# Four graph layers on eight cores: inputs landed in place, degrees and counts taken by TensorE instead of GpSimd sums

## What was changed

**Landing in place.** `A_raw` is laid over `A_lo`, `slab_raw` over `slab`, `W_raw` over `W_lo` and `xT_raw` over `Q_lo`. A DMA writes the raw chunk where its low part will stand, ScalarE copies the high part out of it, and VectorE subtracts in place. The slots `spare`, `stage_more`, `w_stage`, `y0` and nearly all waits of SP are gone.

**No sums.** `P_hi` gets two more columns of ones behind the 256 of each tile (`with_ones`), so that the matmuls with `P_hi` as the moving operand have 258 columns and leave degrees (in `L0`) and counts (in `T`) in column 256. `L0` and `T` therefore take one bank for each tile and not one for two. The node weights come from `ht` times two columns with the high and low part of `w` (L667): 4 matmuls of 2 columns for each of the 16 steps of `Z`.

**Normalisation on VectorE.** The last step of `x1` and `x2` moves from GpSimd to VectorE (`apply`, L1016). GpSimd's first work is the row step of layer L2.

**Order.** All of `XW` now runs ahead of `L0`. The marks `H` are made in 8 instructions of 1024 columns and not 16 of 512. `ht` has 10 places and not 3. The diagonal blocks come as an input of their own (`diag`) and are loaded again to take the identity back. The L3 weights are split on VectorE much later (in the `x3` stage), the others behind the `x1` stage.

```diff
         def _(sp):
-                if h == 0 and m >= SLOTS:
-                    sp.wait_ge(xt_split.sem, xt_split.at(m - SLOTS))
-                elif h == 1:
-                    sp.wait_ge(adj_split.sem, adj_split.at((0, m)))
-                    sp.wait_ge(adj_summed.sem, adj_summed.at((0, m)))
+            for q in range(1, 4):
+                load_xT(q)
+            load_weight(W_L0 + 1)
+            for h, m in ADJ:
+                sp.dma_start(adj_chunk(A_raw, h, m), adjT[...]).then_inc(adjT_full[h, m], 16)
...
+            sp.wait_ge(bank_done.sem, bank_done.at(U_LABELS[-1]))
+            apart(sp)
+            for h in range(2):
+                sp.dma_start(diagonal(A_raw, h), quad(diag[:, HALF * h:HALF * (h + 1)])).then_inc(diag_back, 16)
...
         def _(pe):
+            def neighbours(t, m, signal=None):
+                nc.tensor.matmul(o[:, 0:F + 2], A_hi[:, a:a + P], with_ones(m), start=m == 0, stop=False, skip_group_check=True)
+                nc.tensor.matmul(o[:, 0:F], A_hi[:, a:a + P], tiles_of(P_lo, m), start=False, stop=False, skip_group_check=True)
+                mm = nc.tensor.matmul(o[:, 0:F + 2], A_lo[:, a:a + P], with_ones(m), start=False, stop=last, skip_group_check=True)
...
-            for h in range(2):
-                for g in (2 * h, 2 * h + 1):
-                    support(("XW", g), Q_hi, Q_lo, lambda f: wpair(W_L0 + 1, f))
+            for g in PAIRS:
+                support(("XW", g), Q_hi, Q_lo, lambda f: wpair(W_L0 + 1, f))
...
+                    for i in range(4):
+                        mm = nc.tensor.matmul(psum(("dn", h, 0))[:, 2 * i:2 * i + 2], ht_slot(c)[:, P * i:P * (i + 1)], w_cols[:, 2 * e:2 * e + 2],
+                                              start=(e == 0 and i == 0), stop=(e == NT - 1), skip_group_check=True)
...
         def _(dve):
+            def apply(norm, srcs):
+                dve.wait_ge(rstd_ready.sem, rstd_ready.at(norm))
+                i = stat_slot(norm)
+                for k, (t, src) in enumerate(zip(norm[1], srcs)):
+                    ins = nc.vector.tensor_scalar(tile_(xres, t), src, mv[:, 2 * (i + k):2 * (i + k) + 1], rstd[:, i + k:i + k + 1], ALU.subtract, ALU.mult)
+                ins.then_inc(norm_ready.sem, norm_ready.one(norm))
...
+            for n in range(4, NT):
+                make_h(n)
+            for i in (W_L2A, W_L2A + 1):
+                split_weight(i)
+            for c in HT_ORDER[:HT_AHEAD - NT // 2]:
+                make_ht(c)
+            for i in range(3):
+                u_split(i)
...
         def _(pool):
-            for h, m in ADJ:
-                sum_adj(h, m)
-            add_identity(0)
-            x1(NORMS[0])
-            x1(NORMS[1])
-            add_identity(1)
-            x1(NORMS[2])
-            for k in range(WEIGHED_FIRST):
-                weigh(k)
-            for g in PAIRS:
-                apply_tiles(("x2", (2 * g, 2 * g + 1)))
-                for k in WEIGHED_WITH[g]:
-                    weigh(k)
```

More of the change, by code:

```diff
@@ L40 @@
 W_BETA = [W_L2B, W_L2B + 1]
-W_THEN = [i for i in range(2, WCH) if i not in W_BETA]
-W_ORDER = [W_L0, W_L0 + 1] + W_THEN + W_BETA
-W_PLACE = dict(zip(W_ORDER, [0, 1] + list(range(NT // 2, NT // 2 + NT))))
+W_ORDER = [W_L0, W_L0 + 1, W_L1, *W_BETA, W_L2A, W_L2A + 1, W_L3, W_L3 + 1, W_L3 + 2]
 T_LAG, Y_LAG = 3, 4
@@ L102, in job_labels @@
     job(*(("S0", g) for g in PAIRS))
-    job(("XW", 0), ("XW", 1), ("L0", 0), ("L0", 1), ("deg", 0), ("beta", 0))
-    job(("XW", 2), ("XW", 3))
-    taken += [("L0", 2), ("L0", 3), ("deg", 1)]
-    ended += [("L0", 2), ("deg", 1), ("L0", 3)]
+    job(*(("XW", g) for g in PAIRS))
+    job(*(("L0", t) for t in range(NT)))
+    job(("beta", 0))
     taken += [*U_LABELS[:4], ("L1", 0), ("L1", 1)]
@@ L169, in read_labels @@
 def read_labels():
-    out = [("deg", 0)] + [("L0", t) for t in range(4)] + [("beta", 0), ("deg", 1)] + [("L0", t) for t in range(4, NT)]
+    out = [("L0", t) for t in range(NT)] + [("beta", 0)]
     out += [("L1", t) for t in range(NT)]
+    out.append(("dn", 0, 0))
     for s in range(STEPS):
+        if s == EARLY_H:
+            out.append(("dn", 1, 0))
         if s < NT:
@@ L189, with build @@
 LAST_NORMS = [("x4", (t,)) for t in LAST]
-def build(nc, x, xT, adj, adjT, weights, rows, cols, eye, out):
+def build(nc, x, xT, adj, adjT, diag, weights, rows, cols, eye, out):
     ctx = ExitStack()
@@ L249, in build @@
         warm = sb("warm", 1)
-        bank = [ctx.enter_context(nc.psum_tensor("bank%d" % i, [P, HALF], F32)) for i in range(8)]
+        banks = ctx.enter_context(nc.psum_tensor("banks", [P, 8 * HALF], F32))
         R_hi, R_lo, S_hi, S_lo = (slab[:, i * NT * F:(i + 1) * NT * F] for i in range(4))
@@ new lines, in _ @@
+            for g in PAIRS:
+                support(("XW", g), Q_hi, Q_lo, lambda f: wpair(W_L0 + 1, f))
+            for t in range(4):
+                open_bank(("L0", t))
+            pe.wait_ge(const_made, 3)
+            for m in range(NT):
+                if m % 2 == 0:
+                    pe.wait_ge(split_ready.sem, split_ready.at(("S0", m // 2)))
+                pe.wait_ge(adj_split.sem, adj_split.at((0, m)))
+                for t in range(4):
+                    neighbours(t, m)
@@ L861, in x2 @@
+            for k in (1, 2):
+                root_degrees(k)
+                root(NORMS[k])
+                x1_hi(NORMS[k])
+            diag_hi_part(1)
+            for i in W_ORDER[W_ORDER.index(W_BETA[0]):]:
+                split_weight(i)
             def x2(g):
@@ L1291, in rows_sum @@
+            for f in range(FC):
+                lo_job(("Z", 0, f), fmajor(P_hi, 0, f), fmajor(P_lo, 0, f))
+            weights_of_nodes(0)
             def rows_sum(t):
@@ L1395, in _ @@
             x3_invert(1)
+            for i in range(W_L3, W_L3 + 3):
+                split_weight(i)
             x3_lo(0)
@@ L1573, in of_core @@
             "adjT": adj[b].T,
+            "diag": np.concatenate([adj[b, P * t:P * (t + 1), P * t:P * (t + 1)].T for t in range(NT)], axis=1),
+            "cols": np.concatenate([cols, adj[b, 0].reshape(NT, P).T], axis=1),
         }
@@ L1578 @@
     nc = bacc.Bacc("TRN2", target_bir_lowering=False, num_devices=B)
-    names = ("x", "xT", "adj", "adjT", "weights", "rows", "cols", "eye")
+    names = ("x", "xT", "adj", "adjT", "diag", "weights", "rows", "cols", "eye")
     aps = [nc.dram_tensor(k + "_dram", in_maps[0][k + "_dram"].shape, F32, kind="ExternalInput").ap() for k in names]
```

754 lines of the change are left out of this document (326 added, 428 removed).

## The program it belongs to

```python
# L0: mean aggregation
deg = adj.sum(-1)
x = norm(x + relu(concat(x, adj @ x / max(deg, eps)) @ W.T))
# L1: symmetric normalisation
Ah = adj + I;  dh = rsqrt(Ah.sum(-1))
x = norm(x + relu(dh * (Ah @ (dh * x)) @ K + bias))
# L2: two hypergraph convolutions, H = (adj != 0), w = adj[0]
#   conv(x, W, b) = Dn * (H @ (Be * (H.T @ (x @ W.T)))) + b
#   Be = 1 / H.sum(0),  Dn = 1 / (H @ w) where that is above 0
x = norm(x + conv(layer_norm(relu(conv(x, W1, b1))), W2, b2) + x)
# L3: three graph convolutions with relu between them
x = norm(x + A @ (relu(A @ (relu(A @ (x @ W1) + b1) @ W2) + b2) @ W3) + b3)
```

## The kernel as it stood

| | |
|---|---|
| median of three runs | 281.61 us |
| the same runs, lowest and highest | 281.47, 281.81 us |
| span of the profiled execution, slowest core | 280.0 us |
| spans of the eight cores | 277.5 to 280.0 us |
| busy PE, DVE, ACT, POOL | 252.2, 182.6, 103.2, 90.8 us |
| moved by DMA | 15.69 MB |

### Profiler output for the unedited kernel

How to read it: one execution, slowest core, us unless ns; L and a number is a source line. 1 busy time by engine, 2 the same in 40 slices (tenths; PEclk the granted TensorE clock), 3 DMA queues, 4 the chain that set the end, 5 groups by cost and what they waited for, 6 DMA issues and landing times.

```text
span 280.0 us, 4283 instructions; the slowest of 8 cores (277.5 to 280.0 us)
## 1 busy us (share of the span) xinstructions
PE 252.2 (90%) x1608; PEld 231.0 (82%) x1608; DVE 182.6 (65%) x409; ACT 103.2 (37%) x235; POOL 90.8 (32%) x90
## 2 busy tenths in 40 slices
PE   3599974898898798799999999999999999999993
PEld 3599973887578697688889999998888988899993
DVE  2379999878899998777798608797604511132434
ACT  4385237618463336341355312311205712140000
POOL 0079991050874687600123312022740000000120
PEclk9999996699999799799999999999999999999999
DMA  6999992400048500000000000000000000000112
GB/s 154 218 225 265 298 250 101 138 0 2 0 107 163 146 1 0 2 0 0 0 4 0 2 1 2 0 2 0 0 0 2 0 0 2 0 0 2 39 40 75
DMA packets 9653, 15.69 MB, mean 56 GB/s; under 512 B 1056, under 2 KB 3744, under 8 KB 9632
## 3 DMA queue, kind: packets, MB, share of 16 engines
q1 hardware_dynamic: 9632, 15.41, 20.9%
HBM read 14.36 MB, written 1.05 MB: 55 GB/s over the span
## 4 chain that ended last, share of the span: by engine, by line
PE 57%; DVE 27%; ACT 4%; DMA 4%; issue 3%; POOL 2%; SPq 1%; DVEq 0%; POOLq 0%; ACTq 0%
PE bank L492 51%; PE bank L681 5%; DVE A_lo L989 5%; DVE slab L1001 4%; DVE P_lo L979 4%; DMA spare<-adjT_dram 4%; DVE stats L1033 2%; POOL xres L1465 2%; DVE W_lo L1084 2%; DVE y L1140 2%; DVE Q_lo L981 1%; PE bank L657 1%; ACT y L824 1%; DVE ytmp L1192 1%; DVE y L1118 1%
## 5 line engine op out<-in xcount | busy, mean ns | idle before, releaser
L1465 POOL TENSOR_SCALAR xres<-ytmp,negm,rstd 128x256 f32<-128x256 f32 x22 | 14.5, 668 | 89.7 <-DVE rstd L1057 89.7
L492 PE MATMUL bank<-A_hi,slab 128*128 128x512 f32 x128 | 39.7, 389 | 0.0
L492 PE MATMUL bank<-P_hi,slab 128*128 128x256 f32 x128 | 32.8, 294 | 3.5 <-DVE P_lo L979 3.5
L492 PE MATMUL bank<-P_lo,slab 128*128 128x256 f32 x128 | 32.4, 290 | 0.0
L492 PEld LDWEIGHTS bank<-P_hi,slab 128*128 128x128 f32 x128 | 25.6, 200 | 4.2 <-issue 4.2
L492 PE MATMUL bank<-W_hi,Q_hi 128*128 128x256 f32 x64 | 21.8, 341 | 7.4 <-DVE Q_lo L1092 4.5
L492 PEld LDWEIGHTS bank<-A_hi,slab 128*128 128x128 f32 x128 | 24.0, 188 | 4.9
L492 PE MATMUL bank<-P_hi,A_hi 128*128 128x256 f32 x64 | 20.2, 316 | 6.4 <-DVE A_lo L989 6.4
L492 PEld LDWEIGHTS bank<-P_lo,slab 128*128 128x128 f32 x128 | 25.7, 201 | 0.0
L770 ACT ACTIVATE std<-mv,eps 128x2 f32<-128x2 f32 (+2 forms) x24 | 7.1, 297 | 49.6 <-DVE mv L1043 49.6
L492 PE MATMUL bank<-A_lo,slab 128*128 128x512 f32 x64 | 24.9, 389 | 0.0
(11 more groups left out here) (157 smaller groups left out, 719.8 us busy)
## 6 DMA issues: line engine op xcount, KB each, us to landing
stage<-adj_dram SPq DMA_DIRECT2D x13, 256.0 KB, 3.9
w_stage<-weights_dram SPq DMA_DIRECT2D x9, 256.0 KB, 9.6
spare<-adjT_dram SPq DMA_DIRECT2D x8, 256.0 KB, 9.5
stage<-adjT_dram SPq DMA_DIRECT2D x8, 256.0 KB, 9.0
xres<-x_dram SPq DMA_DIRECT2D x1, 1024.0 KB, 14.5
stage<-xT_dram SPq DMA_DIRECT2D x3, 256.0 KB, 8.5
stage_more<-adj_dram SPq DMA_DIRECT2D x3, 256.0 KB, 4.2
out_dram<-xres SPq DMA_DIRECT2D x3, 256.0 KB, 2.2
```

What stands on the lines that cost most here:

```text
L492: mm = nc.tensor.matmul(o, s, v, start=(start and i == 0), stop=(stop and i == len(passes) - 1), skip_group_check=True)
L1465: ins = nc.gpsimd.tensor_scalar(d, s, negm[:, i + k:i + k + 1], rstd[:, i + k:i + k + 1], ALU.add, ALU.mult)
```

## A guess before measuring

Before Z, waiting and low clock on TensorE were taken as bounding, with VectorE slowed beside GpSimd. Span 280.0 - 21.8 (earlier Z) + 6.4 (small matmuls) = 264.6; median 1.6 above, so 266, range 259 to 272.

## On the chip

Faster: a run takes 4.8% less time than it did.

The kernel after takes 267.59 us, median of 4 runs (266.81 to 269.35), where the kernel before, in runs beside it, takes 281.54 us (280.92 to 281.81): 0.952 of the time, 95% interval 0.949 to 0.955. The forecast was 266 with 259 to 272. The steps in between came 0.6 to 1.7 us before the forecast on the median core and 0.9 to 2.0 us behind it on the slowest one, and some terms of the sum were mis-sized.

The account below looks back on a forecast made before the run.

Parts of the forecast that it names:

- VectorE stays slow: Rival: loads or ScalarE, not GpSimd, slowed the marks; VectorE's work up to L1 grows 10 us, total 276; chance 0.10.
- the loads come late: Rival: at 200 GB/s the last adj row lands at 65 us, needed at 61; 4 to 5 us more, 271; chance 0.12.
- slower than before: Rival: two-column matmuls in Z overlap nothing, 0.44 us each, 28.2 us in all, total 288; chance 0.04.
- VectorE is faster than I add up: Rival: TensorE never waits after 8.55 us; floor 256.8, halfway 258 to 262; chance 0.13 for below 262.
- The clock's rise: Early in TensorE's run, during S0 and XW: high clock from 14.7 us, with no gap after 8.55 us.
- the start of the list: VectorE's first normalisation, when tile 3 of L0 is out: starts at 33.0 us, against 52.16 before.
- VectorE's list: VectorE's operations from the first normalisation to the U splits, before L1: they set the pace, 36.0 us, ending at 69.0.
- The wait ahead of L1: TensorE after U, until VectorE's U splits are done: a new wait of 3.9 us.
- its price in clock: Matmuls at the low clock level after TensorE's wait before L1: 1.6 us lost.
- Z: Stage after T on TensorE: begins at 98.6 us instead of 120.39, 21.8 us gained.
- The small matmuls: 64 matmuls of 2 columns in Z, each with a whole weight load: 0.10 us each, 6.4 us in all.
- The loads: Input arrival: last adjT chunk at 27 us, x at 31, diagonal at 33, last adj row near 53, all before needed.

Follow-up runs that it names:

- e9_before_gpsimd_freed: Kernel before, with GpSimd's additions and products cut to 8 columns (degrees and node weights wrong), waits and slots kept: 265.87 us, ratio 0.942.
- e7_gpsimd_beside_marks: Kernel after, with GpSimd given 16 spare products of 512 columns beside the marks, two for each, unawaited where they run: 280.47 us, ratio 0.997.
- e3_half_support_later: Kernel after, with the second half of XW put back between the two halves of L0: 266.47 us, ratio 0.948.

## Looking back

### Why the prediction held, and where it missed

**The mechanism was right.** VectorE at full speed gave the time: `e9_before_gpsimd_freed` shows that freeing GpSimd alone is enough, `e7_gpsimd_beside_marks` that 12.9 of the 14 us are gone again when VectorE is slowed beside its marks. The rivals "VectorE stays slow", "the loads come late" and "slower than before" fell; of the first, "VectorE is faster than I add up", 1.1 us came true.

**The clock's rise and the start of the list: missed on the slowest core.** I let TensorE run without a gap from 8.55 us on. On core 4 the second piece of xT was used at 8.54, as assumed, but at 12.32 TensorE had waited 0.85 us for the third, and the high level began at 17.6 us instead of 14.7, so that eight more matmuls than I had assumed ran at the low level. The gap makes 1.1 us and these 0.8, and the first degree copy is at 34.98 instead of 33.0 on core 4. On the eight cores the high level began between 9.3 and 17.6 us (12.2 on the median core), latest on the two with the latest degree copies; the median core had that copy at 32.4.

**VectorE's list: 34.9 us instead of 36.0**, from 34.98 to 69.91 on core 4, and 34.92 to 34.94 on the seven others. The marks of 1024 columns take 0.60 from start to start, where I had set 0.67.

**The wait ahead of L1: 3.04 us instead of 3.9; its price in clock 2.3 us instead of 1.6.** 25 distances of 0.213 instead of 0.12 are 2.3 us. I had priced it by the shorter stretch behind the stall at 94.63.

**Z: 100.45 instead of 98.6** on the slowest core, 97.0 on the median of the cores. The 1.9 us are the late start (2.0) and a longer way from `L1` to `Z` (0.9), less what the list was short (1.1).

**The small matmuls: 7.1 us instead of 6.4.** This is the term of the sum that was mis-sized: 0.11 each, of which 0.09 lies between two small ones and the rest in the next large one, which starts 0.31 us before its follower instead of 0.23. The size is near that of the one-column matmuls before, 0.10 us, which have a new load each as well. No run issued such matmuls with the weights kept, so that the load is the cause, and not the columns, is likely and not shown.

**The loads.** I had `x` at 31 us. In the kernel after it came at 28.9 to 34.8 us, 31.6 on the median core, and its user ran at 33.9 to 37.5; on two cores less than 0.3 us lay between the two. That it cost nothing was near.

**After Z** nothing changed, as said: 142.4 us, and 142.35 before.

The misses add up. On core 4 the start was 2.0 us late, the list 1.1 short, the way from `L1` to `Z` 0.9 long (0.7 of it the clock), the small matmuls 0.7 dearer, and the large ones of `Z` start 0.233 us apart where I had 0.227, 0.4 over all: 2.9 us, and the span is 267.6 instead of 264.6. The median of the times is 1.6 above the forecast. That the total came so near is in part luck: on the median core `Z` began 1.6 us early, and the small and large matmuls of `Z` took 1.1 us more, so that the two misses nearly cancel (a span of 264.0 against 264.6). What stays open: which piece of xT is late, and when the high level begins, differs from core to core, and what sets it was not tried.

### What to carry to other kernels

Read the lengths of one operation in the presence and absence of its neighbour before moving work: an operation on GpSimd that is on nobody's path can more than double the time of the VectorE operations beside it (0.61 to 1.41 us), and here freeing GpSimd was by itself enough for the whole gain. Work taken from one engine goes where the trace shows idle time in that same stretch; the eight sums on VectorE take 1.2 us each of its time and cost the kernel some 2.3, the 64 matmuls on the busiest engine cost 7.1. When a term is removed, the next late thing may be a load that nobody had waited for so far (`x` in `e3_half_support_later`), so its landing belongs in the sum as well.
